# Projection weights and normed tokens: transposes on TensorE with plain loads, in place of transposing transfers

### What does this kernel compute?

```
x: (4, 4096, 1024) float32
x = x + layernorm(attention(layernorm(x)))      # 16 heads of 64, qkv_w, proj_w, softmax over 4096 keys
x = x + layernorm(ffn(layernorm(x)))

attention:  qkv = x @ qkv_w.T + qkv_b;  o = softmax(q k.T / 8) v;  out = o @ proj_w.T + proj_b
ffn:        router (top 2 of 8 experts), two iterations of
              ctrl  = gelu(ctx @ w1 + b1) @ w2 + b2        for a shared and for 8 routed experts
              x, v  = step(ctrl, x, v, mu)                 sigmoids, softplus, mixed by router and halt gate
            out = xf + integration_weight * (gelu(x @ refine_w1 + b1) @ refine_w2 + b2)
```

### Which lines change?

`proj_w` is no longer copied to HBM in bfloat16 in the first block. In attention GpSimd's queue loads it, cast, into a new buffer `pwst`; after the last exponential TensorE transposes it in 64 pieces of 128x128, and ScalarE copies the 8 results from PSUM to `projwT`. In the projection block TensorE transposes each block's normed tokens `hxf` (8 pieces), in the order of its work behind the matmuls of the third block after it; ScalarE copies the result to `hxT`, and SyncE stores it turned, as `s_xfT`. The projection's PSUM goes from four pairs of banks to three. In the FFN each group's tokens come by two plain loads of 256 KB in place of one transposing load.

```diff
-    s_pw = spill("s_pw", [D, D], BF16)
-    s_xf = spill("s_xf", [TOK, D], BF16)
+    s_xfT = spill("s_xfT", [16, 128, D], BF16)
...
 def pre_gpsimd(g):
-        for k in range(8):
-            g.dma_start(out=s_pw[k * 128:(k + 1) * 128, :], in_=proj_w[k * 128:(k + 1) * 128, :]) \
-                .then_inc(sem["d_spw"], 16)
...
 def att_sync(e):
-        e.dma_start_transpose(out=projwTv, in_=s_pw).then_inc(sem["d_pwT"], 16)
...
 def att_gpsimd(g):        # behind the loads of the FFN's weights
+        for k in range(8):
+            g.dma_start(out=pwst[:, k * 1024:(k + 1) * 1024], in_=proj_w[k * 128:(k + 1) * 128, :]) \
+                .then_inc(sem["d_pw"], 16)
...
 def att_tensor(t):        # at its end
+        t.wait_ge(sem["a_exp"], 1024)
+        t.wait_ge(sem["d_pw"], 128)
+        for k in range(8):
+            if k >= 4:
+                t.wait_ge(sem["a_pt"], k - 3)
+            for c in range(8):
+                mm = t.transpose(bank(k % 4).bitcast(BF16)[:, c * 128:(c + 1) * 128],
+                                 pwst[:, k * 1024 + c * 128:k * 1024 + (c + 1) * 128], identb)
+            mm.then_inc(sem["t_pt"], 1)
...
 def att_scalar(a):        # at its end
+        for k in range(8):
+            a.wait_ge(sem["t_pt"], k + 1)
+            a.activation(out=projwTv[:, :, k * 128:(k + 1) * 128],
+                         in_=bank(k % 4).bitcast(BF16).rearrange("p (c n) -> p c n", c=8), func=AF.Copy) \
+                .then_inc(sem["a_pt"], 1)
...
 def head_sync(e):
-            e.wait_ge(sem["a_xf"], B + 1)
-            e.dma_start(out=s_xf[B * 128:(B + 1) * 128, :], in_=hxf[B % 3]).then_inc(sem["d_sf%d" % (B % 3)], 16)
+            if B >= 3:
+                store_turned(e, B - 3)
+        for b in range(13, 16):
+            store_turned(e, b)
...
+    def store_turned(e, b):
+        e.wait_ge(sem["a_xt"], b + 1)
+        e.dma_start(out=s_xfT[b], in_=hxT[b % 2]).then_inc(sem["d_st%d" % (b % 2)], 16)
...
 def head_tensor(t):
+        def turn(b):
+            t.wait_ge(sem["a_xf"], b + 1)
+            if b >= 2:
+                t.wait_ge(sem["a_xt"], b - 1)
+            for c in range(8):
+                mm = t.transpose(pt[b % 2][:, c * 128:(c + 1) * 128], hxf[b % 3][:, c * 128:(c + 1) * 128], identb)
+            mm.then_inc(sem["t_xt"], 1)
+
         for B in range(16):
-            if B >= 4:
-                t.wait_ge(sem["v_p2"], B - 3)
+            if B >= 3:
+                t.wait_ge(sem["v_p2"], B - 2)
             for hf in range(2):
-                ps = bank(2 * (B % 4) + hf)
+                ps = bank(2 * (B % 3) + hf)
...
             mm.then_inc(sem["t_p"], 1)
+            if B >= 3:
+                turn(B - 3)
+        for b in range(13, 16):
+            turn(b)
...
 def head_scalar(a):
             if B >= 3:
-                a.wait_ge(sem["d_sf%d" % (B % 3)], 16 * (B // 3))
+                a.wait_ge(sem["t_xt"], B - 2)
             a.activation(out=hxf[B % 3], in_=hx2[B % 3], func=AF.Identity, scale=rs2[:, B:B + 1],
                          bias=nb2[:, B:B + 1]).then_inc(sem["a_xf"], 1)
+            if B >= 2:
+                copy_turned(a, B - 2)
+        copy_turned(a, 14)
+        copy_turned(a, 15)
+
+    def copy_turned(a, b):
+        a.wait_ge(sem["t_xt"], b + 1)
+        if b >= 2:
+            a.wait_ge(sem["d_st%d" % (b % 2)], 16 * (b // 2))
+        a.activation(out=hxT[b % 2], in_=pt[b % 2], func=AF.Copy).then_inc(sem["a_xt"], 1)
...
 def load_tokens(g):
-            e.dma_start_transpose(out=xfTv, in_=s_xf[g * 256:(g + 1) * 256, :]).then_inc(sem["d_xfT"], 16)
+            for b in range(2):
+                e.dma_start(out=xfTv[:, :, b * 128:(b + 1) * 128],
+                            in_=s_xfT[2 * g + b].rearrange("p (c n) -> p c n", c=8)).then_inc(sem["d_xfT"], 16)
```

More of the change, by code:

```diff
@@ L139, in build_nc @@
     projb_r = nxt("projb_r", 1024, BF16)
+    pwst = nxt("pwst", 8 * 1024, BF16)
     ATT = place[0]
@@ L159, in build_nc @@
     hxf = [nxt("hxf%d" % i, 1024, BF16) for i in range(3)]
+    hxT = [nxt("hxT%d" % i, 1024, BF16) for i in range(2)]
     hst = nxt("hst", 24, F32)
@@ L294, in pre_gpsimd @@
                 .then_inc(sem["d_spw"], 16)
-        g.wait_ge(sem["d_spw"], 16 * 24)
+        g.wait_ge(sem["d_spw"], 16 * 16)
     def pre_sync(e):
@@ L567, in build_nc @@
     sems("v_kone", "d_K0", "d_K1", "d_Q0", "d_Q1", "d_V0", "d_V1", "t_qk", "a_exp", "t_av",
-         "v_on", "d_dn", "v_rc", "d_rc", "d_rb", "v_na", "d_bc", "d_pwT", "d_iw", "d_fbr", "d_wt",
+         "v_on", "d_dn", "v_rc", "d_rc", "d_rb", "v_na", "d_bc", "d_pw", "t_pt", "a_pt", "d_iw", "d_fbr", "d_wt",
          "g_zero", "d_f2l", "g_f2", "d_f2s")
@@ L609, in att_sync @@
         e.wait_ge(sem["d_bc"], 16)
-        e.wait_ge(sem["d_pwT"], 16)
         e.wait_ge(sem["d_f2s"], 256)
@@ L722, in build_nc @@
         block.vector(att_vector)
-    sems("t_p", "v_m1", "g_r1", "v_p2", "v_m2", "g_r2", "a_xf")
+    sems("t_p", "v_m1", "g_r1", "v_p2", "v_m2", "g_r2", "a_xf", "t_xt", "a_xt", "d_st0", "d_st1")
     for k in range(3):
-        sems("d_hx%d" % k, "d_s2_%d" % k, "d_sf%d" % k)
+        sems("d_hx%d" % k, "d_s2_%d" % k)
     def head_sync(e):
@@ L737, in head_sync @@
                     .then_inc(sem["d_hx%d" % (B % 3)], 16)
-            e.wait_ge(sem["a_xf"], B + 1)
-            e.dma_start(out=s_xf[B * 128:(B + 1) * 128, :], in_=hxf[B % 3]).then_inc(sem["d_sf%d" % (B % 3)], 16)
+            if B >= 3:
+                store_turned(e, B - 3)
+        for b in range(13, 16):
+            store_turned(e, b)
         for k in range(3):
             e.wait_ge(sem["d_s2_%d" % k], 16 * ((18 - k) // 3))
-            e.wait_ge(sem["d_sf%d" % k], 16 * ((18 - k) // 3))
-    def head_tensor(t):
+        for k in range(2):
+            e.wait_ge(sem["d_st%d" % k], 128)
+    def store_turned(e, b):
+        e.wait_ge(sem["a_xt"], b + 1)
+        e.dma_start(out=s_xfT[b], in_=hxT[b % 2]).then_inc(sem["d_st%d" % (b % 2)], 16)
+    def head_tensor(t):
+        def turn(b):
[5 more added lines that the diff above has]
+            mm.then_inc(sem["t_xt"], 1)
         for B in range(16):
-            if B >= 4:
-                t.wait_ge(sem["v_p2"], B - 3)
+            if B >= 3:
+                t.wait_ge(sem["v_p2"], B - 2)
             for hf in range(2):
-                ps = bank(2 * (B % 4) + hf)
+                ps = bank(2 * (B % 3) + hf)
                 t.matmul(ps, onesb[0:1, :], projb_r[0:1, hf * 512:(hf + 1) * 512], start=True, stop=False)
@@ L762, in head_vector @@
                 for hf in range(2):
-                    v.bn_stats(hst[:, 6 * hf:6 * hf + 6], bank(2 * (B % 4) + hf))
+                    v.bn_stats(hst[:, 6 * hf:6 * hf + 6], bank(2 * (B % 3) + hf))
                 v.drain()
@@ L772, in head_vector @@
                     v.wait_ge(sem["a_xf"], b - 2)
-                v.scalar_tensor_tensor(hx2[k], bank(2 * (b % 4), 2), hrs[:, b:b + 1], hx[k], ALU.mult, ALU.add) \
+                v.scalar_tensor_tensor(hx2[k], bank(2 * (b % 3), 2), hrs[:, b:b + 1], hx[k], ALU.mult, ALU.add) \
                     .then_inc(sem["v_p2"], 1)
@@ L919, in part_a @@
         def part_a(g):
-            t.wait_ge(sem["d_xfT"], 16 * (g + 1))
+            t.wait_ge(sem["d_xfT"], 32 * (g + 1))
             if g >= 2:
```

### What did one profiled run look like?

The page is one execution under the profiler, slowest core; times in us unless marked ns, Lnnn a source line. Parts: engine busy times, 40 slices in busy tenths (PEclk is TensorE's granted clock), DMA queues, the critical chain, the costliest instruction groups (busy, mean ns, idle before and its releaser), DMA issues. The chain is left out here.

```text
span 2660.7 us, 35968 instructions; the slowest of 8 cores (2643.4 to 2660.7 us)
## 1 busy us (share of the span) xinstructions
PE 2212.1 (83%) x11152; PEld 1027.1 (39%) x11152; DVE 1049.2 (39%) x1411; ACT 1646.7 (62%) x1928; POOL 232.0 (9%) x316
## 2 busy tenths in 40 slices
PE   5999981999999999999998757778787878878785
PEld 3434430333333333333333224535353444444442
DVE  5434641000010000100002855675756666666661
ACT  1343331999999999999994245545455555554541
POOL 1200003101000000000000400001010101010102
PEclk9999995999999999999998878889989898889888
DMA  9983419932223221122102730334342424242436
GB/s 176 165 133 98 135 66 133 103 70 53 57 53 64 57 41 29 29 43 39 29 9 62 263 87 8 80 103 143 103 143 92 154 95 152 87 159 88 151 112 212
DMA packets 247221, 257.75 MB, mean 97 GB/s; under 512 B 153649, under 2 KB 167985, under 8 KB 244866
## 3 DMA queue, kind: packets, MB, share of 16 engines
q1 hardware_dynamic: 199746, 218.24, 30.6%
q0 software_dynamic: 47296, 37.21, 9.0%
HBM read 222.94 MB, written 52.69 MB: 104 GB/s over the span
## 5 line engine op out<-in xcount | busy, mean ns | idle before, releaser
L696 ACT ACTIVATE Ab<-pf 128x1024 bf16<-128x1024 f32 x1024 | 943.3, 1194 | 59.4 <-PE pf L679 58.4
L679 PE MATMUL pf<-Ab,Vb 128*65 128x512 bf16 x2048 | 611.2, 379 | 69.3 <-ACT Ab L696 36.7
L665 PE MATMUL pf<-QTa,KTa 65*128 65x512 bf16 x2048 | 609.9, 379 | 30.5 <-DMA QTa<-C 29.6
L679 PEld LDWEIGHTS pf<-Ab,Vb 128*65 128x65 bf16 x2048 | 223.2, 110 | 310.2 <-issue 87.7
L1090 ACT ACTIVATE T<-pf 128x1024 f32<-128x1024 f32 x240 | 240.0, 1023 | 148.8 <-PE pf L973 63.0
L708 DVE COPY Osb<-pf 65x1024 f32<-65x1024 f32 x32 | 39.1, 1221 | 683.8 <-PE pf L679 683.8
L665 PEld LDWEIGHTS pf<-QTa,KTa 65*128 65x128 bf16 x2048 | 146.8, 96 | 355.2 <-issue 316.3
L968 PE MATMUL pf<-CW,HL 128*128 128x512 bf16 x480 | 158.3, 446 | 52.0 <-ACT T L1090 52.0
L395 PE MATMUL pf<-XnT,wT 128*128 128x512 bf16 x768 | 181.8, 383 | 2.0 <-DVE wT L445 1.0
L527 ACT ACTIVATE sqt<-Kst 128x512 bf16<-128x512 bf16 x64 | 40.3, 630 | 171.5 <-DVE Kst L470 171.3
L1021 PE MATMUL pf<-ring,hrT 128*128 128x512 bf16 x512 | 132.1, 411 | 6.0 <-DMA ring<-s_fw 5.1
(11 more groups left out here) (216 smaller groups left out, 2515.5 us busy)
## 6 DMA issues: line engine op xcount, KB each, us to landing
ring<-s_fw SPq DMA_DIRECT2D x384, 256.0 KB, 5.1
xt<-xb SPq DMA_DIRECT2D x32, 512.0 KB, 10.1
s_v<-Vst SPq DMA_DIRECT2D x8, 1040.0 KB, 6.2
Vb<-s_v SPq DMA_DIRECT2D x16, 520.0 KB, 9.9
s_kt<-Kst SPq DMA_DIRECT2D x8, 1024.0 KB, 4.2
KTa<-s_kt SPq DMA_DIRECT2D x16, 512.0 KB, 6.3
rb<-s_rc SPq DMA_DIRECT2D x32, 256.0 KB, 3.8
f2f<-fw SPq DMA_DIRECT2D x16, 512.0 KB, 7.4
```

Of the source, the lines that this page charges most:

```text
L665: mm = t.matmul(bank(2 * (m % 3) + hf), KTa[bi][0:65, kt * 128:(kt + 1) * 128], QTa[bi][0:65, q0:q0 + 512], start=True, stop=True)
L679: mm = t.matmul(bank(6 + hf)[0:65, :], Vbv[:, kt, :], Abuf[m % 3][:, hf * 512:(hf + 1) * 512], start=kt == 0, stop=kt == 31)
L696: a.activation(out=Abuf[m % 3], in_=bank(2 * (m % 3), 2), func=AF.Exp, scale=0.125) \
```

### What were the times without the change?

| | |
|---|---|
| time, median of 3 runs | 2656.72 us (2655.07 to 2658.24) |
| the profiled execution: its own time | 2662.29 us |
| the profiled execution: span of its slowest core | 2660.7 us (cores 2643.4 to 2660.7 us) |
| busy: TensorE, ScalarE, VectorE, GpSimd | 83%, 62%, 39%, 9% of the span |
| attention | about 400 to 1438 us of the span |
| projection block | about 1438 to 1528 us |
| FFN | from 1528 us |

### What did the forecast say?

In the projection block TensorE (4.44 us a block) and VectorE (4.57 us) were taken as close limits. Turns +6, tail +2, clock -1.5 and plain loads -2.5 made about +4 us: 2661.0 us, range 2653 to 2668 us.

### What happened to the run time?

The edit hardly moved the run time (+0.20%).

The changed kernel takes 2665.49 us (median of 20 runs) against 2660.05 us for the kernel before, run beside it: a ratio of 1.0020, 95% interval 1.0011 to 1.0028. That is 5.3 us more, between 2.9 and 7.4 us. The forecast of 2661.0 us was set against the first three runs of the kernel before, 2656.72 us, so it said 4 us more. Some executions of every kernel run longer, by up to 10%, with a lower granted clock on some cores; the medians count them, the ratios leave them out.

What follows compares the result with a forecast made beforehand.

Steps and rivals of the forecast that it cites:

- Attention's end costs nothing: Attention's end: TensorE idles 10.59 us during the last division, and the 64 transposes with eight copies take some 9 us, costing nothing.
- Six microseconds for the turns inside the block: Projection block: each of 12 turns adds about 0.6 us, less VectorE's 0.13 us of slack, some 0.5 us each; 6 us.
- Two microseconds for the tail: Projection block's end: the last block adds its turn and copy before its store, 0.6 + 1.0 us, near 2 with handovers.
- One to two microseconds from a better clock: Projection's start: TensorE working in attention's idle gap should start the projection at a better clock, 1 to 2 us back.
- Two to three microseconds from plain loads: FFN's start: the 7.32 us transposing load becomes two plain loads put at 5 us, 2 to 3 us back.
- The FFN's later groups: FFN after its start: the later groups' token loads come well ahead of their use.

### Why the sum was right and most of its terms were not

The cause of the 5.3 us is the projection block's end. Behind the last layernorm the kernel now turns and copies the last tokens before it can store them, and since all engines meet before the FFN starts, that chain, the tail, lies on the path: from the start of the last norm to the issue of the FFN's first token load it takes 7.81 us in place of 3.83. The block ahead of it grew by 1.7 us, and the new loads give back some 0.5 us in the mean of the profiled executions, which is not clear of the spread between cores. With the last four of 16 token blocks left unturned the tail was 3.94 and 3.98 us again in two profiled executions. Of two sets of runs of that kernel one was too wide to decide (1.0024 of the kernel before, 0.9996 to 1.0051); the other gave 1.0003 (0.9994 to 1.0013). With only those four turned the tail was 7.73 us and the time 1.0009 (0.9998 to 1.0019), which by itself excludes neither a loss of 4 us nor none.

The prediction was 4 us more: 6 us for the turns inside the block, 2 for the tail, less 1.5 for a better clock and 2.5 for the plain loads. Measured were 1.7, 4.0, less than 0.2 and about 0.5. The total came out by luck, because the errors cancelled.

**Attention's end costs nothing: right.** The 64 transposes and 8 copies end a microsecond before the last softmax division begins, and with the weights' part of the change alone the kernel took 1.0004 of the time before (0.9993 to 1.0015).

**Six microseconds for the turns inside the block: the step that failed.** The forecast set TensorE's round of 4.44 us a block against VectorE's 4.57, a room of 0.13 us, and charged each of 12 turns (8 transposes of one block's tokens, 0.6 us) with what goes beyond it, some 0.5 us. The mechanism held, and both sizes were off. TensorE's 4.44 us was a mean over 71 us that holds the first block, 7.19 us long and much of it at half clock; every later block took 4.30 us, so the room was 0.27 us. And a turn, 0.61 us long, lengthened TensorE's round by 0.45 us only, to 4.75. That leaves 0.18 us a turn, some 2 us for the twelve, where the time from VectorE's first residual sum to its last, the block's own length, grew by 1.7 us, from 67.60 to 69.30. With every turn done twice TensorE's round is 5.19 us, 0.6 us over VectorE's own, and that time was 7.05 us over the kernel before, so by then each further microsecond is paid in full. TensorE's last matmul did start 5.77 us later, close to the forecast 6, but it was not the block's end: before the change VectorE's last sum started 9.5 us behind it, now 5.3, and 4.2 of the 5.77 us went into that lag.

**Two microseconds for the tail: mis-sized, it took 4.0.** The forecast counted one turn and one copy at their prices in the middle of a block. On one core, from the end of the last norm to the end of the last copy, 4.06 us pass. The copy of block 13 comes first in ScalarE's order, and the turn waits for its buffer; the turn itself takes 1.01 us and not 0.61, at a granted clock of 0.50 and not 1.00; the copy waits 1.07 us for a store that holds the second of two buffers. A chain at the end of a stage is made of waits on buffers and of order, as well as of work.

**One to two microseconds from a better clock: wrong, next to nothing came.** TensorE was idle 5.57 us before the projection in place of 10.8, but the clock had fallen again when the matmuls began; from the first projection matmul to the first sum it was 12.92 us against 13.09, while single cores of either kernel range from 12.1 to 13.4.

**Two to three microseconds from plain loads: mis-sized, about 0.5.** The forecast put two plain loads at 5 us in place of 7.32. On the changed kernel's slowest core they hold the path for 7.13 us behind the second issue, 7.73 us behind the first; in the kernel before, on its slowest core, the transposing load held it for 7.32 us. From the issue to the first FFN matmul, the three kernels with a transposing first load took 8.19, 7.63 and 7.63 us (medians of 8 cores), and the five profiled executions with plain loads 7.04, 7.97, 7.04, 7.76 and 6.87 us: 7.8 and 7.3 us in the mean. Single cores range from 5.5 to 11.3 us, so this difference is not clear of the spread. The Trainium skill, "Advanced Engine Details and Errata", section X-Bar Transpose (TRN2), says that transposing DMAs on this chip are as fast as regular ones. This trace agrees: over the FFN, on the slowest cores, one transposing load of 512 KB lands 5.2 us after its issue in the median, and each of the two plain loads of 256 KB 4.4 us after its own.

**Three pairs of PSUM banks, not priced in the forecast, cost nothing.** With three pairs and no turn ahead of the last matmul, TensorE waited 2.4 us more for banks, and first to last sum took 67.60 us, as with four.

The FFN's later groups had been expected to get their tokens well ahead of use, and they did: on all 8 cores of both kernels TensorE waits for a token load once, in the first group. What stays open is whether these loads slow anything else there. The FFN's length varies by more than 10 us between cores of one execution, so an effect of one or two microseconds could not be seen.

### What carries over to other kernels?

Before work is added to an engine, compare its round with that of the engine that sets the pace, block against block at the same clock; a mean over the stage takes in the slow start and hides room. Look also at how far the engine's last instruction lies ahead of the stage's end: that lag absorbs extra work until it is used up, and then every microsecond counts. Work that is hidden in the middle of a stage is paid in full behind its last piece, with the waits for buffers and the slower clock on top, so price the last piece by itself, from the last instruction to the next stage's first. A transposing load that lands no later than plain loads is not worth replacing by instructions on a busy path.

### What did the runs show of the hardware?

Transposes held TensorE's clock where idleness let it go; what the forecast hoped for from this, a better clock at the projection's start, did not come. Windows of core 2 around attention's end (length, busy time of the five engines, granted clock, DMA share, GB/s), first the kernel before, whose last values matmul ends at 1424.86 us:

```profile
1427.40:1430.20 2.80, 0.00 (x0) 0.00 (x0) 0.20 (x1) 0.00 (x0) 0.00 (x0) 0.56 0.05 3
...
1435.70:1437.50 1.80, 1.80 (x5) 0.53 (x6) 0.00 (x0) 0.00 (x0) 0.00 (x0) 0.50 0.42 77
```

Then the changed kernel, whose last values matmul ends at 1428.57 us and whose transposes end at 1433.64 us:

```profile
1430.90:1433.70 2.80, 1.82 (x24) 1.39 (x24) 0.20 (x1) 2.80 (x5) 0.00 (x0) 1.00 0.05 3
1433.70:1436.50 2.80, 0.00 (x0) 0.00 (x0) 0.00 (x0) 2.80 (x4) 0.00 (x0) 0.80 0.27 91
...
1439.20:1441.00 1.80, 1.79 (x5) 0.53 (x6) 0.00 (x0) 0.00 (x0) 0.00 (x0) 0.50 0.41 43
```

The clock stays at 2.4 GHz (1.00) through the transposes and falls in the idle time behind them; in the kernel before it falls in the stretch where the transposes now run. The other cores and runs agree. The transposes end 5.07 us behind the last values matmul; at that point the clock was still 1.00 on all 8 cores of each of the six profiled executions that have them, and already 0.50 on all 8 cores of the two that have not (the kernel before, and the one that loads its weights by a transposing transfer as before). Both kernels start the projection at 1.2 GHz (0.50). The Trainium skill, "TensorE: Matmul & The Clock Gate", section Part 4: PE-mode transpose, says that the full clock doesn't engage for transposes, and gives about 390 ns for one of 128x128 by itself and about 275 ns within one kernel. Here the measurement differs as to a clock that is already up: it did not fall while they ran. Whether they would raise a clock that is down is not shown. Eight of them fit into 0.61 us at the full clock and 1.01 us at half.
